# Moving GpSimd's scatters and small operations around the hand-over of a cross-attention and mixture-of-experts kernel

## The diff under test

All of it is in the order of work. The parts of the down weights that were taken at ticks 58 and 62 are taken at ticks 16 and 20, and GpSimd adds each part one tick later than before. TensorE waits for all down weights at tick 3 of the expert stage, where it first needs them, and not before tick 0. At the end of the sweep the last norms, gaps and turned gaps stand between scatters and no longer after all of them. The rows of the last four sequences are scattered after blocks 2, 5, 18 and 22 and no longer after 2, 5, 8 and 11. After 9 blocks, after each of the last four rows and after one scatter at the end of the sweep, GpSimd does a "rest": two dependent multiplications of a 128x2 tile, whose result nothing uses.

```diff
-SUMS_AT = sorted([*range(TB * 2 + 3, B, TB), B - 6, B - 2])
+SUMS_AT = sorted([*range(TB * 2 + 3, B, TB), TB * 4, TB * 5])
 assert len(SUMS_AT) == 2 * E
+ADDED_AT = [t + 1 for t in SUMS_AT]
+ROWS_AT = [2, 5, 18, 22]
+RESTS_AT = [2, 3, 4, 5, 6, 7, 18, 22, 23]
...
             pe.wait_ge(wg_loaded, 16 * E)
-            pe.wait_ge(dn_ready, 2 * E)
...
                 if t == 3:
                     pe.wait_ge(x1_ready, B)
+                    pe.wait_ge(dn_ready, 2 * E)
...
+            def rest(i):
+
+                if i >= 1:
+                    pool.wait_ge(rested, 2 * i)
+                pool.tensor_tensor(pause[:, 1, :], pause[:, 0, :], pause[:, 0, :], ALU.mult).then_inc(rested, 1)
+                pool.wait_ge(rested, 2 * i + 1)
+                pool.tensor_tensor(pause[:, 0, :], pause[:, 1, :], pause[:, 1, :], ALU.mult).then_inc(rested, 1)
...
             pool.memset(nhalf[:], -0.5).then_inc(set_up, 1)
+            pool.memset(pause[:], 1.0).then_inc(set_up, 1)
...
-            pool.wait_ge(set_up, 1)
+            pool.wait_ge(set_up, 2)
...
-                if t in SUMS_AT:
-                    down_parts(SUMS_AT.index(t))
+                if t in ADDED_AT:
+                    down_parts(ADDED_AT.index(t))
...
-            for n in range(SWEEP - 10, B - TB):
-                scatter_x1(n)
+            rests = iter(range(2 * len(RESTS_AT) + TB))
+            last = range(SWEEP - 10, B - TB)
+            scatter_x1(last[0])
+            rest(next(rests))
+            scatter_x1(last[1])
             norms(NB - 1)
+            scatter_x1(last[2])
             gaps(NB - 1)
+            scatter_x1(last[3])
             turn_gaps(NB - 1)
             for q in range(2 * NQ):
                 scatter_block(q)
-                if q % 3 == 2 and q // 3 in range(TB):
-                    scatter_x1(B - TB + q // 3)
+                if q in RESTS_AT:
+                    rest(next(rests))
+                if q in ROWS_AT:
+                    scatter_x1(B - TB + ROWS_AT.index(q))
+                    rest(next(rests))
```

More of the change, by code:

```diff
@@ L130, in xattn_moe @@
         base = sb("base", [2 * E], BF16)
-        nhalf = sb("nhalf", [2, TB])
+        nhalf, pause = sb("nhalf", [2, TB]), sb("pause", [2, 2])
         pad, zeros = sb("pad", [ZW]), sb("zeros", [S])
@@ L191, in xattn_moe @@
         mask_loaded = sem("mask_loaded")
-        set_up, ones_set, pad_set, before_ready = sem("set_up"), sem("ones_set"), sem("pad_set"), sem("before_ready")
+        rested, set_up, ones_set, pad_set, before_ready = sem("rested"), sem("set_up"), sem("ones_set"), sem("pad_set"), sem("before_ready")
         st1_done, mv1_ready, early_step, norm_step, xn_ready = map(sem, ("st1_done", "mv1_ready", "early_step", "norm_step", "xn_ready"))
```

## The computation

```python
# layernorm, cross-attention on the sequence's own context, residual
attn = softmax(where(mask, layernorm(x) @ ctx.T / sqrt(512), -1e30)); x = x + attn @ ctx
# layernorm h, router with softmax, top 2 of 8 experts, weights w
h = layernorm(x); scores = softmax(h @ G); w = top-2 scores at their experts
out = sum_e w[e] * (down_w[e] @ (silu(gate_w[e] @ h) * (up_w[e] @ h)) + lora_B[e] @ (lora_A[e] @ h))
x = x + out
```

## The kernel as it stood

| | before |
|---|---|
| device time, median of 3 | 528.5 us (524.48, 528.5, 529.98) |
| profiled execution, own time | 524.63 us |
| profiled execution, span | 522.7 us |
| TensorE matmul busy | 496.4 us (95%) |
| VectorE busy | 464.6 us (89%) |
| ScalarE busy | 342.6 us (66%) |
| GpSimd busy | 293.5 us (56%) |
| DMA, mean rate over the span | 362 GB/s |
| share of the last chain: TensorE | 76% |
| share of the last chain: issue, VectorE, GpSimd | 5%, 4%, 3% |

### Its profile

How to read it: one execution, slowest core, us unless ns; L and a number is a source line. 1 busy time by engine, 2 the same in 40 slices (tenths; PEclk the granted TensorE clock), 3 DMA queues, 4 the chain that set the end, 5 groups by cost and what they waited for, 6 DMA issues and landing times.

```text
span 522.7 us, 16154 instructions
## 1 busy us (share of the span) xinstructions
PE 496.4 (95%) x4040; PEld 437.7 (84%) x4040; DVE 464.6 (89%) x1843; ACT 342.6 (66%) x927; POOL 293.5 (56%) x423
## 2 busy tenths in 40 slices
PE   7999999999999998698999999999999999999994
PEld 6787888888888877586988899989999999999982
DVE  5899999999999996577898899989999999999885
ACT  4777888878777886566777787778444444444441
POOL 4227767676768776734775444444545454545444
PEclk9999999999999998989999999999999999999997
DMA  8999999999999999999997999979999999999832
GB/s 303 391 335 328 398 403 391 406 405 393 404 398 398 406 313 323 379 343 385 326 348 267 389 381 383 354 295 358 416 414 416 415 416 416 416 414 416 323 130 75
DMA packets 65608, 189.10 MB, mean 362 GB/s; under 512 B 9583, under 2 KB 9711, under 8 KB 65521
## 3 DMA queue, kind: packets, MB, share of 16 engines
q1 hardware_dynamic: 44352, 120.20, 61.7%
q0 software_dynamic: 20800, 67.65, 32.7%
q10 hardware_dynamic: 368, 0.22, 0.1%
HBM read 114.04 MB, written 78.73 MB: 369 GB/s over the span
## 4 chain that ended last, share of the span: by engine, by line
PE 76%; issue 5%; DVE 4%; POOL 3%; DMA 2%; ACT 1%; another core or an unknown queue 1%; POOLq 0%; DVEq 0%; ACTq 0%
PE bank L519 13%; PE rd L519 12%; PE bank L497 11%; PE bank L370 7%; PE rd L535 6%; PE rd L536 6%; PE rd L410 4%; PE rd L383 4%; PE bank L349 4%; PE rd L411 4%; PE rd L526 3%; DMA x_sb<-in_x 2%; PE rd L390 1%; POOL x_rows L1186 1%
## 5 line engine op out<-in xcount | busy, mean ns | idle before, releaser
L674 ACT COPY hT<-bank 128x512 f32<-128x512 f32 x140 | 81.9, 585 | 59.0 <-PE bank L497 55.1
L1186 POOL DMA_INDIRECT x_rows<-xe x64 | 64.9, 1014 | 42.2 <-DVE xe L797 22.9
L519 PE MATMUL bank<-wg_sb,hT 128*128 x560 | 81.3, 289 | 3.0 <-ACT hT L674 2.6
L519 PE MATMUL rd<-wg_sb,hT 128*128 x560 | 80.7, 287 | 0.0
L370 PE MATMUL bank<-cc_sb,xnT 128*128 128x136 f32 x512 | 80.4, 286 | 0.0
L519 PEld LDWEIGHTS bank<-wg_sb,hT 128*128 128x128 f32 x560 | 73.3, 192 | 3.8 <-issue 3.7
L519 PEld LDWEIGHTS rd<-wg_sb,hT 128*128 128x128 f32 x560 | 73.3, 192 | 0.1
L535 PE MATMUL rd<-dn_a,ggT_a 128*128 x140 | 67.6, 483 | 2.5 <-DVE ggT_b L1076 1.5
L370 PEld LDWEIGHTS bank<-cc_sb,xnT 128*128 128x128 f32 x512 | 68.7, 192 | 0.6 <-issue 0.3
L1201 POOL DMA_INDIRECT out_x<-z_shared x41 | 39.9, 973 | 43.0 <-issue 29.7
L1086 DVE SCALAR_TENSOR_TENSOR z_shared<-rd,z_shared 128x512 f32<-128x512 f32 x77 | 57.7, 749 | 2.1 <-issue 0.3
(11 more groups left out here) (185 smaller groups left out, 1186.8 us busy)
## 6 DMA issues: line engine op xcount, KB each, us to landing
cc_sb<-in_cc SPq DMA_DIRECT2D x64, 532.0 KB
z_shared<-z_rows SPq DMA_DIRECT2D x41, 516.0 KB
x_sb<-in_x SPq DMA_DIRECT2D x64, 256.0 KB
z_own<-z_rows SPq DMA_DIRECT2D x29, 516.0 KB
z_shared<-x_rows SPq DMA_DIRECT2D x36, 260.0 KB
z_own<-x_rows SPq DMA_DIRECT2D x34, 260.0 KB
z_rows<-pad SPq DMA_DIRECT2D x8, 516.0 KB
wg_sb<-in_wg SPq DMA_DIRECT2D x8, 288.0 KB
```

The source lines that it names most:

```text
L519: mm = pe.matmul(gu_ps[q % 2][:, 0:GU], hT[:, q % 2, k, :], wg_flat[:, bass.ds(at + k * GU, GU)], start=(k == 0), stop=(k == KD - 1))
L674: act.copy(hT[:, q % 2, :, :], hT_ps[q % 2][:].rearrange("p (k s) -> p k s", k=KD)).then_inc(hT_ready, 1)
L1186: pool.indirect_dma_start(out=x1_rows[:, :], out_offset=rows_at(row, ROW1), in_=row, in_offset=None, bounds_check=ROWS - 1, oob_is_err=Fal ...
```

## A guess before measuring

It took full DMA engines and 98% busy TensorE to bound the sweep, TensorE at 99% the expert stage. From 528.5 us, 2.1 us of stalls and a few tenths for one sum fewer gave 526.0 us, range 521.0 to 530.5.

## Measured

New time over old: 1.005, so close to no change.

| | before | after |
|---|---|---|
| device time, median of 42 runs each | 526.56 us | 528.72 us |
| lowest to highest | 523.13 to 532.96 | 527.24 to 532.31 |
| profiled execution, span | 522.7 us | 527.4 us |
| VectorE busy | 464.6 us (89%) | 479.1 us (91%) |
| TensorE matmul busy | 496.4 us (95%) | 493.5 us (94%) |

The ratio of after to before is 1.005, with a 95% interval from 1.0037 to 1.0063: slower by half a per cent. The ratios in this document are worked out from the single runs and are not the quotients of the medians; the two can differ by up to 2 us. VectorE does the same 1843 instructions, and is busy 14.5 us longer.

What follows compares the result with a forecast made beforehand.

Steps and rivals of the forecast that it cites:

- nothing lost elsewhere: Whole kernel outside the hand-over: the change was taken to cost no time later, 0 us in the sum.
- only the hand-over could change the time: Sweep and expert stage: nothing shortens either, so only about 200 to 260 us, with 8.7 us TensorE idle, can give time.
- A few tenths from one sum fewer at the end of the sweep: End of the sweep: one 1.27 us sum fewer there was to give back a few tenths of a us.
- Half of the two idle times in the hand-over back, 2.1 us: Hand-over: of TensorE's waits of 2.23 us before 221.4 and 2.04 us before 246.2, half was to come back.
- The feared way to be slower: Expert stage: block 33, needed at about 290 us, waits for the last rows; TensorE stands 4 us, kernel about 532 us.
- crowded scatters hold up instructions: Hand-over: the 2.23 and 2.04 us idle times were taken for fetches or signals held up behind dense GpSimd scatter packets.

## Looking back

### Why the prediction was wrong

The forecast was 526.0 us, a small gain from the hand-over and nothing lost elsewhere; measured were 528.7 us against 526.6, a ratio of 1.005. The 528.7 us lie in the stated range, but the kernel became slower and not faster. The forecast started from 528.5 us, the median of three runs; by 42 runs the kernel before takes 526.6. So a change of -2.5 us was forecast and one of +2.2 came.

**The step that failed: that only the hand-over could change the time.** The prediction said that nothing in the change shortens the sweep and that nothing is lost, and never asked whether something lengthens it: the one-tick delay of GpSimd's 16 additions is not in it at all. The sweep was read as a stage of full DMA engines with TensorE 98% busy. VectorE was as full as TensorE there: 58.79 of 60 us busy from 60 to 120 us. With the additions a tick later, each met one of two tiny writes of VectorE, the token numbers or the row weights, which were then held until the addition of 1.28 us ended. The token numbers went from 168 to 867 ns in the mean, the row weights from 158 to 379, together 14.8 us of VectorE, and the sweep ended 7.2 us later (last x1, the attention result added to x, at 221.5 us, for 214.3). **This hold is the main cause of the measured outcome.** It is shown by runs, not only by the overlap. With the additions back in their own tick and all else changed, the sweep ended at 216.4 us and the kernel took 522.7 us. With the additions late and nothing else changed, the sweep ended at 221.7 us and the kernel took 534.0 us, where the kernel before took 527.0. With the additions late but the token numbers written one tick earlier, the sweep ended at 212.6 us and the kernel took 519.5 us.

**A few tenths from one sum fewer at the end of the sweep.** The sign was wrong. The two sums moved from ticks 58 and 62 to 16 and 20, alone, made the kernel 2.6 us slower (529.6 us). Their additions fell on the token numbers twice, 1.6 us each. It is where they landed that cost, and not the early loads: with the token numbers out of the way, the same two sums early went with the shortest sweep of all these runs.

**Half of the two idle times in the hand-over back, 2.1 us.** The direction was right and the size too small. Of two kernels with the two sums early and the additions in their own tick, whose sweeps ended at 216.5 and 216.4 us, the one with the old hand-over took 529.56 and the one with the new hand-over 522.73 us: 6.8 us. The sum had left out the clock. Behind each of the two idle times the kernel before had TensorE at a granted clock of 0.50 for over 3 us, some 1.7 us more each by the count of its matmuls; the changed kernel had 1.00 throughout the hand-over.

What in the new hand-over does it is only in part known. With the rests left out, two idle times of TensorE came back in the trace (1.6 and 2.1 us), and in no trace with rests does it have one of that kind before 268 us, also not with the last rows behind blocks 8 and 11. This points to the rests. But without them the changed kernel took 529.6 us, not told apart from 528.7: they and the two scatters behind blocks 18 and 22 put GpSimd's second table and its lanes (a small tile that TensorE sums) later, for which TensorE then waited 1.4 and 2.3 us. With the rests kept and the last rows behind 8 and 11 again the kernel took 532.8 us, 4.1 more. There GpSimd came late to the second table, VectorE waited 4.33 us for it (1.00 in the changed kernel), TensorE 3.77 us, and TensorE's clock was 0.50 from 273 to 279 us. So the later rows gain by keeping the rests from delaying the table. The norms between scatters and the later wait for the down weights were not tried apart.

**The feared way to be slower**, block 33 waiting for the last rows, did not come: the last rows went out at 283 us, 26 us later than before, and no wait of TensorE up to 320 us was ended by a load.

Put in a row, the runs give 526.6 + 2.6 (two sums early) - 6.8 (hand-over) + 6.0 (additions late, 528.7 - 522.7) = 528.4 us. This is bookkeeping and no check, since the steps are differences between the same kernels. By the ratios the last two would be about 8.5 us each, so each is good to some 2 us. Without the two sums early the late additions cost 7.0 us.

What makes ScalarE and TensorE stand in the hand-over of the kernel before is open. These idle times are in all four traces without rests and in none of the four with them, but that crowded scatters hold up instructions, as I had argued, was not shown.

### What to carry to other kernels

Moving an operation of GpSimd by one tick changes which operation of VectorE it meets, also where GpSimd itself has time to spare: look in the timeline for what runs beside it before and after. The ones to keep clear are VectorE operations with two SBUF inputs, and `tensor_scalar` from SBUF to SBUF, however small; statistics or operations that read a bank may run beside it. This was seen with additions of 128x512 on GpSimd. And look for a second full engine in a stage before calling a move free: here VectorE had 1.2 us to spare in 60. An idle time of TensorE can cost more than its length: here about 1.7 us more, where the clock fell to 0.50 behind it.

### What was not expected of the hardware

A write of four elements a partition took up to 1.97 us, longer than the addition of 1.28 us that held it. In the changed kernel it began before the addition's record did:

```profile
206.66 1.97 DVE L879 TENSOR_SCALAR xe<-const_sb 128x4 int32<-128x4 f32 x1
```

where the addition ran from 207.31 to 208.60 us. VectorE's operation ended with the addition, but was held 0.65 us ahead of its start. The row weights above show the same: they started at 61.95 us, within GpSimd's scatter, and the addition behind it at 62.58. Before the change a scatter with no addition behind it held nothing: the row weights at 61.83 us took 0.16 us beside a scatter from 61.71 to 62.68. In each case of such a lead GpSimd's scatter ran right ahead of the addition. What holds VectorE in that lead is not told by these runs; GpSimd's recorded times are rough, which may be a part of it.
